# A decoder layer: first norm's statistics behind the residual in all groups, cross-attention queries one step sooner

**Profiler page.** One profiled execution on the slowest core, in us unless ns is written; L12 is line 12 of the kernel. 1 busy time (PEld: TensorE's weight loads), 2 busy tenths in 40 slices (PEclk: granted clock), 3 DMA queues, 4 the chain that ended last, 5 costly groups with the idle time before them and its releaser, 6 DMA issues.

```text
span 259.0 us, 6609 instructions
## 1 busy us (share of the span) xinstructions
PE 234.5 (91%) x2416; PEld 212.2 (82%) x2416; DVE 186.0 (72%) x482; ACT 140.5 (54%) x475; POOL 97.2 (38%) x146
## 2 busy tenths in 40 slices
PE   7749999999979989899987899899999899999991
PEld 7738879998868878788776789799889799999981
DVE  2376965879867696657795399874899658777863
ACT  3455685867755368466359332555543564544450
POOL 2463994353731336222155101451234222442432
PEclk9995999999999999999999999999999999999999
DMA  5990022279574003303004203051000000000000
GB/s 133 302 281 16 5 70 81 54 169 253 130 196 150 0 3 94 96 1 87 13 2 129 57 4 96 4 146 42 3 0 2 25 3 1 3 20 3 1 20 20
DMA packets 25271, 17.60 MB, mean 68 GB/s; under 512 B 4302, under 2 KB 24280, under 8 KB 24664
## 3 DMA queue, kind: packets, MB, share of 16 engines
q1 hardware_dynamic: 23480, 16.66, 24.4%
q10 hardware_dynamic: 1760, 0.53, 1.0%
HBM read 11.69 MB, written 5.25 MB: 65 GB/s over the span
## 4 chain that ended last, share of the span: by engine, by line
PE 58%; DMA 13%; DVE 11%; POOL 7%; issue 4%; SPq 3%; ACT 2%; POOLq 0%; DVEq 0%; ACTq 0%
PE bank L1273 11%; PE bank L1032 8%; PE bank L1033 8%; PE bank L1034 8%; PE bank L1038 7%; DMA QP<-MXT 4%; PE bank L1076 4%; DMA X<-in_x 4%; PE bank L1115 4%; DMA q_rows<-QT 4%; PE bank L1254 3%; POOL EX L528 2%; PE bank L1102 2%; PE bank L1237 2%; DMA QP<-q_rows 2%
## 5 line engine op out<-in xcount | busy, mean ns | idle before, releaser
L668 ACT ACTIVATE EX<-bank,NMX 128x128 f32<-128x128 f32 x128 | 45.6, 368 | 34.9 <-DVE NMX L846 34.6
L528 POOL TENSOR_TENSOR EX<-EX,RCP 128x512 f32<-128x512 f32 x32 | 33.4, 1044 | 57.3 <-DVE RCP L956 56.9
L648 ACT ACTIVATE SG<-bank 128x512 f32<-128x512 f32 x32 | 19.1, 597 | 39.1 <-PE bank L1034 39.0
L1273 PE MATMUL bank<-WD,HT 128*128 128x128 f32 x256 | 35.1, 280 | 2.0 <-DVE MR L919 1.0
L1273 PEld LDWEIGHTS bank<-WD,HT 128*128 128x128 f32 x256 | 31.2, 191 | 3.6 <-DVE HT L900 2.5
L907 DVE COPY PTs<-bank 128x512 f32<-128x512 f32 x32 | 22.1, 689 | 16.6 <-PE bank L1038 16.4
L880 DVE SCALAR_TENSOR_TENSOR SG<-SG,bank 128x512 f32<-128x512 f32 x32 | 21.9, 683 | 16.5 <-ACT SG L648 16.4
L537 POOL TENSOR_TENSOR Z<-WY,Z 128x256 f32<-128x256 f32 x27 | 19.7, 728 | 32.6 <-ACT WY L661 32.6
L839 DVE TENSOR_REDUCE NMX<-bank 128x4 f32<-128x512 f32 x32 | 21.8, 682 | 9.9 <-PE bank L1163 9.9
L668 ACT ACTIVATION_READ_ACCUMULATOR EX<-bank,NMX 128x1 f32 x128 | 26.4, 206 | 0.0
L698 ACT ACTIVATE E<-bank 128x512 f32<-128x512 f32 x32 | 17.6, 595 | 15.1 <-PE bank L1237 15.1
(11 more groups left out here) (163 smaller groups left out, 612.6 us busy)
## 6 DMA issues: line engine op xcount, KB each, us to landing
k_rows<-KT SPq DMA_DIRECT2D x12, 192.0 KB, 3.9
KP<-k_rows SPq DMA_DIRECT2D x4, 576.0 KB
q_rows<-QT SPq DMA_DIRECT2D x12, 192.0 KB, 2.4
QP<-q_rows SPq DMA_DIRECT2D x4, 576.0 KB
GUD<-in_L_ffn_gate_w SPq DMA_DIRECT2D x4, 256.0 KB, 5.1
GUD<-in_L_ffn_up_w SPq DMA_DIRECT2D x4, 256.0 KB, 7.0
GUD<-in_L_ffn_down_w SPq DMA_DIRECT2D x4, 256.0 KB, 5.7
WV<-in_L_attn_Wv SPq DMA_DIRECT2D x1, 512.0 KB, 8.1
```

The lines of the kernel that those rows point to most:

```text
L528: g.tensor_tensor(e, e, RCP[:, n % 4, :, None].broadcast_to([P, HU, P]), ALU.mult).then_inc(s["p_norm"], 1)
L668: ins = a.activation(EX[:, n % 3, j * P:(j + 1) * P], bank[S_BANK[n % 3]][:, j * P:(j + 1) * P], ACT.Exp, bias=NMX[:, n % 4, j:j + 1], acc ...
L1273: ins = mm(to[:, h2 * D:(h2 + 1) * D], HT[:, f % 2, i, h2 * P:(h2 + 1) * P], WD[:, e, i, :], start=i == 0, stop=i == 1)
```

**Timings so far.**

| | before |
|---|---|
| time, median of 3 runs | 260.05 us (258.44 to 264.14) |
| profiled execution: its own time, its span | 261.07 us, 259.0 us |
| busy in the span: TensorE matmul / weight load | 234.5 us (91%) / 212.2 us (82%) |
| busy: VectorE / ScalarE / GpSimd | 186.0 us (72%) / 140.5 us (54%) / 97.2 us (38%) |
| mean granted TensorE clock | 0.985 of full speed |
| chain that ended last, by engine | PE 58%, DMA 13%, DVE 11%, POOL 7%, issue 4% |

**Task.**

```python
x = _layernorm(x + attn(x, ln_gamma, ln_beta, Wq, Wk, Wv, Wo))      # 16 heads, softmax
x = _layernorm(x + xattn(memory=ctx, query=x, b, seq_len))          # logits + b + mask, softmax
x = _layernorm(x + ffn(x, router_w, gate_w, up_w, down_w))          # 8 experts, top 2
```

```python
k_mem, v_mem = jnp.split(memory, 2, axis=2)
Q = _split_heads(query, NUM_HEADS) * dh ** (-0.5)
logits = jnp.einsum('bhqd,bhkd->bhqk', Q, Kh) + b
logits = logits + MASK_VALUE * (1.0 - valid)[:, None, None, :]
out = jnp.einsum('bhqk,bhkd->bhqd', jax.nn.softmax(logits, axis=-1), Vh)
```

**Modification.** In groups 0 to 2 the statistics of `Y` move on VectorE from the middle of step `Y_STEP + 1` to the end of step `Y_STEP`, right behind the residual sum, as group 3 had it already. `Q_STEP` of these groups becomes `Y_STEP`, one step less. By it the normalisation on VectorE, the transposes on TensorE and their place in the rotation of the banks, the three-way split, the sending of `q_rows` and the reading back into `QP` move one step forward. `X_STEP`, and so the steps of the scores, are unchanged, as is all of group 3. The instructions are the same in kind and number.

```diff
-Q_STEP = lambda g: Y_STEP(g) + (0 if g == NG - 1 else 1)
+Q_STEP = Y_STEP
...
-                for grp in range(NG - 1):
-                    if Y_STEP(grp) + 1 == n:
-                        first_norm_stats(grp)
                 for grp in range(NG):
                     if Q_STEP(grp) + 1 == n:
...
                         v.tensor_tensor(Y[:, :, :], shared("pj", p)[:, 0:GB * D].rearrange("t (b d) -> t b d", b=GB),
                                         Y[:, :, :] if second else X[:, bs, :], ALU.add).then_inc(s["y_added"], 1)
-                        if p == 2 * NG - 1:
+                        if second:
                             first_norm_stats(grp)
```

**Predicted.** In steps 11 to 30 TensorE, working in program order almost without a gap, was taken to set the time: busy time plus waits. 260.05 - 3.9 (waits) + 3 (normalisation) gave about 259 us, range 256.0 to 262.5.

**After the run.** The edit cost 1.2% of the run time.

The changed kernel takes 262.82 us (median of 11 runs, 261.12 to 263.83) against 259.74 us (median of 11, 258.44 to 264.14) before: 1.2% slower, ratio 1.0119 with a 95% interval of 1.0088 to 1.015. Some executions of one kernel are slower than the rest, and the ratios and intervals here leave them out while medians and ranges hold all, so a ratio need not be the quotient of two medians.

A forecast was written before the change was run, and what follows sets the result against it.

The forecast's parts named there:

- What moves with the step: SyncE's queue: query rows sent one step sooner land before the row maxima come; no instruction added, no cost for other transfers.
- The way to a slower end that was named: Later maxima and normalisation throw TensorE back 2.5 us a group, transfer waits return elsewhere: 264 us; slower by over 2%: 0.08.
- Gain from the row maxima: Two blocks of transposed scores wait 2.2 us together for maxima queued in SyncE behind the query rows; these waits go.
- Gain from the query rows of group 0: Group 0's first cross scores wait 1.7 us for the query rows; sending them one step sooner removes it.
- Cost of the earlier normalisation: Normalisation and query transposes in the even step delay TensorE 1 us in each of groups 0 to 2, about 3 us.
- The statistics behind the residual sum: On VectorE the statistics move ahead of the output copy and push it back by almost 1 us.

**Why the prediction was wrong.**

The main cause of the 1.2% is the order in which SyncE issues transfers. The queries' way out to memory and back moved one step forward in SyncE's stream, and in group 0 that put it ahead of a load of expert weights which had gone out before it. SyncE waits in order, so a load that needed nothing from the queries was issued at 69.22 us instead of together with its neighbour at about 60 us. TensorE waited 3.73 us for it and then ran for some 4 us at a mean granted clock of 0.57: together 5.5 us between one step and the next, in the profiled execution. With SyncE's order for group 0 put back and all the rest of the change kept, the kernel took 258.14 us, 0.4% less than before (ratio 0.9961, 0.9929 to 0.9994). With that order alone put into the kernel before, it took 266.95 us, 2.4% more by the ratio (1.0142 to 1.034).

The prediction was 260.05 us, less 3.9 us of waits for transfers, plus 3 us for the normalisation, about 259 us. Point by point:

- **What moves with the step.** The prediction read SyncE's queue for the row maxima, where it forecast a gain, and not for what else stands in it. This is the step that failed: the loads of expert weights, which now come behind the query rows, were put at nothing without a reason, and the sum lacked a term of 5.5 us in the profiled execution (about 4 us by the two ratios, 1.0119 for the change and 0.9961 with SyncE's order put back). Both of its ingredients were to be had: the loads of the weights are in the same stream of SyncE, in a loop whose steps interleave with those of the queries, and the trace of before showed SyncE standing at the queries for 5.7 us, from 60.81 to 66.47 us. The way to a slower end that was named, TensorE thrown back 2.5 us a group by the normalisation and the maxima while the waits for transfers come back elsewhere, had the wrong cost: a wait for a transfer did come, but for another part of the kernel, and the normalisation cost far less.
- **Gain from the row maxima, 2.2 us.** Two blocks of transposed scores waited for maxima that SyncE held behind the landing of the query rows; a step sooner that landing was to be over before they came. Right in kind: these waits are gone after the change, and with groups 1 and 2 alone moved the kernel took 258.05 us, ratio 0.9944 (0.9903 to 0.9985). In the trace the landing is over in time only for the second block; the first maxima are ready at 106.54 us and still issued 0.76 us later, behind the landing, against 2.17 us before. The kernel's steps also show that they are the maxima of groups 0 and 1, held behind the query rows of groups 1 and 2; the prediction called the first group 1's, which changes no time.
- **Gain from the query rows of group 0, 1.7 us.** The first cross scores waited this long for these rows, in one profiled execution. The wait was 1.65 us there, 0.6 us with the statistics alone moved, and not there at all with groups 1 and 2 alone moved, though group 0's queries left in their old step in both. Moving group 0 as well, with SyncE's order kept, changed 258.05 to 258.14 us: nothing that shows. (The step was put at about 3.5 us; from step 11 to step 31 one lasted 4.4 us on average. In the profiles the query rows of group 0 left 2.2 us sooner, at 64.27 in place of 66.47 us.)
- **Cost of the earlier normalisation, 1 us in each of three groups.** The mechanism is there, TensorE waits for the normalisation 1.05, 0.97 and 0.41 us in groups 0 to 2, but its price was put too high. In groups 1 and 2 it replaces waits of 0.78 and 0.76 us for VectorE's copy, which came a little later in TensorE's order. Against the kernel before, the steps fall back 0.4, 0.7 and 0.1 us in the three groups, about 1.2 us in place of 3.
- **The statistics behind the residual sum.** They cost nothing by themselves that shows: moved alone, the kernel took 259.27 us, ratio 1.0005 (0.9959 to 1.0051).

So two of the terms were too large, a gain of 1.7 us that does not show and a cost of 3 us that was about 1.2 us. They stand on opposite sides of the sum and nearly cancel: without the missing term the forecast gain of 0.9 us would have met the 0.4%, about 1 us, that was measured with SyncE's order put back, and that would have been luck. The missing term decided the sign.

**What to carry to other kernels.**

Before a producer is moved forward, list everything that the issuing engine of its transfers does between the old place and the new, and ask of each what it now stands behind: a wait in an in-order queue is paid by the transfers behind it, which may belong to another part of the kernel. Put transfers that need nothing ahead of those that wait. A wait that stands in one profiled execution is one sample of what a change can gain: here the same wait, which ends with a transfer, was 1.65, 0.6 and 0 us in three kernels that send these rows in the same step.

**What the hardware showed unexpectedly.**

The granted clock of TensorE fell with a single wait. In the changed kernel it was 1.00 in the stages up to 76 us, also while TensorE stood for 3.73 us, then 0.57 on average over the 4 us from 76 us, when the wait ended, and 1.00 again from 80 us on; a wait of 1.65 us in the kernel before left it at 1.00. In the run with SyncE's order alone changed, TensorE stood 6.63 us, until 77.92 us; the clock fell while it stood (0.55 from 74 to 78 us) and was 0.60 over the next 4 us. As an estimate from these clocks, the two waits cost about 1.7 and 1.6 us more than themselves. Both are single executions, and how often the clock falls so is not shown: of the 11 runs of the changed kernel the fastest, 261.12 us, had a mean granted clock of 0.988 over the whole run, the others 0.973 to 0.984. The Trainium skill ("TensorE: Matmul & The Clock Gate", section "What's actually happening") has the clock go to 1.2 GHz when TensorE idles and back to 2.4 GHz when it is busy again; the granted clocks of both runs agree.
